# Start of an audio tower kernel: TensorE matmuls on a constant first, pixels copied apart by taps on ScalarE, first clips loaded in two parts

## The diff under test

TensorE gets five matmuls of 128x128 by 128x512 on a tile set to zero ahead of its first real matmul, and one more behind each of the next two. ScalarE copies the samples of the first set apart, one contiguous tile of 256 for each tap (xd), between its copies of the turned samples, and writes the inverse root in the same order (rd), so that VectorE multiplies contiguous operands. The load of the first two clips is split by rows: GpSimd issues the loads of the first eight of each eleven rows when these rows are stored, SyncE those of the last three when all are.

```diff
--- before.py
+++ after.py
@@ -148,6 +148,9 @@
                ("AF", [P, NRING, T1], F32), ("Y23", [P, 2, 3, T1], F32), ("sq23", [P, 4, T1], F32))
 SETS = (("xs", [P, XW], F32), ("XT0", [P, 2, SBLK * P], F32), ("TG", [P, BLK, NTAP], F32),
         ("prod", [P, 2, STEP_T * K0], F32), ("red", [P, 2, STEP_T], F32), ("var0", [P, CH], F32), ("rstd0", [P, CH], F32))
+FRONT = (("xd", [P, K0, CH], F32), ("rd", [P, CH], F32))
+EARLY_ROWS = 8
+WARM = 5
 SET_ROWS = (("S", [P, SR, 2, CH], F32R), ("ps", [P, 3, CH], F32))
 PROLOGUE = (("S0", [P, SR0, 2, CH], F32R), ("Gs", [NTAP, NTAP], F32), ("shifts", [NTAP, SHIFT + BW + 1], F32),
             ("last", [NTAP, BW + 1], F32), ("c0", [P, NTAP], F32), ("c0c", [P, NTAP], F32),
@@ -188,7 +191,8 @@
         at.enter_context(nc.sbuf_tensor(name, [P, size // 4], F32))
 
     with ExitStack() as at:
-        skip(at, "gap3", FIRST_FREE * GS * T3 * 4)
+        lay(at, FRONT)
+        skip(at, "gap3", FIRST_FREE * GS * T3 * 4 - row_bytes(FRONT))
         lay(at, SETS)
     lay(base, BASE)
     with ExitStack() as at:
@@ -304,6 +308,9 @@
         self.w_in = sem("w_in")
         self.const_in = sem("const_in")
         self.ones_set = sem("ones_set")
+        self.warm_set = sem("warm_set")
+        self.apart = sem("apart")
+        self.rd_ready = sem("rd_ready")
         self.ident_in = sem("ident_in")
         self.shifts_set = sem("shifts_set")
         self.gram_steps = sem("gram_steps")
@@ -327,7 +334,7 @@
         self.wsetup = sem("wsetup")
         self.mlp_in = sem("mlp_in")
         self.psetup = sem("psetup")
-        self.r_first = [sem(f"r_first{i}") for i in range(RSLOTS)]
+        self.r_first, self.r_early = sem("r_first"), sem("r_early")
         self.r_in = [sem(f"r_in{i}") for i in range(RSLOTS)]
         self.conv0_done = sem("conv0_done")
         self.h0_high = sem("h0_high")
...
@@ -498,10 +505,10 @@
             store(m)
         rows_stored(sp, 0)
         sp.wait_ge(ones_out, 1)
-        for clip in range(RSLOTS):
-            for first, end, src in ((0, 2 * NTAP, 0), (2 * NTAP, TAPROWS, 0)):
-                rows = scratch[src:src + end - first, clip * T0:(clip + 1) * T0]
-                sp.dma_start(R[first:end, clip, :].bitcast(F32), rows).then_inc(s.r_first[clip], 16)
+        for at, src in ((0, 0), (NTAP, NTAP), (2 * NTAP, 0)):
+            rows = scratch[src + EARLY_ROWS:src + NTAP, 0:RSLOTS * T0]
+            sp.dma_start(R[at + EARLY_ROWS:at + NTAP, :, :].rearrange("k c t -> k (c t)").bitcast(F32), rows)\
+                .then_inc(s.r_first, 16)
         load_x(1)
 
         def step(g, par):
@@ -579,6 +586,11 @@
             nc.gpsimd.tensor_copy(buf[:, :, 0, c, w + 1:w + 2], buf[:, :, 0, c, w:w + 1].bitcast(F32))\
                 .then_inc(a_pads, 1)
 
+        for m in range(EARLY_ROWS - SR0, EARLY_ROWS):
+            pool.wait_ge(row_out(m), 16 * (row_times(m) + 1))
+        for at, src in ((0, 0), (NTAP, NTAP), (2 * NTAP, 0)):
+            rows = scratch[src:src + EARLY_ROWS, 0:RSLOTS * T0]
+            pool.dma_start(R[at:at + EARLY_ROWS, :, :].rearrange("k c t -> k (c t)"), rows).then_inc(s.r_early, 16)
         borders0(0, 0)
 
         def step(g, par):
@@ -624,12 +636,22 @@
                 act.wait_ge(row_out(m), 16 * row_times(m))
             nc.scalar.activation(row_slot(m)[:, 0, :], ps[:, m % 3, :], ACT.Copy).then_inc(high_ready, 1)
 
+        def taken_apart(k):
+            nc.scalar.activation(xd[:, k].rearrange("p (r q) -> p r q", r=4), phases(k), ACT.Copy).then_inc(s.apart, 1)
+
         def roots(group):
             act.wait_ge(inv_ready, group + 1)
-            nc.scalar.activation(rstd0[:, :], var0[:, :], ACT.Sqrt).then_inc(rstd_ready, 1)
-
+            dst, src = (rstd0[:, :], var0[:, :]) if group else \
+                (rd[:, :].rearrange("p (r q) -> p r q", r=4), var0[:, :].rearrange("p (q r) -> p r q", r=4))
+            nc.scalar.activation(dst, src, ACT.Sqrt).then_inc(rstd_ready, 1)
+
+        act.wait_ge(x_in, 16)
         for j in range(NSTEP):
             turned_out(j)
+            if j:
+                taken_apart(j - 1)
+        for k in range(NSTEP - 1, K0):
+            taken_apart(k)
         roots(0)
         for m in range(NTAP):
             high(m)
@@ -746,6 +768,7 @@
             ins.then_inc(wsetup, 1)
             dve.wait_ge(wsetup, count[0])
 
+        nc.vector.memset(W1[:, 0, :].bitcast(F32), 0.0).then_inc(s.warm_set, 1)
         nc.vector.memset(onesC[:, :], 1.0 / P).then_inc(ones_set, 1)
         nc.vector.memset(XT0[ONES:ONES + 32, :, :], 1.0)
         chain(nc.vector.memset(shifts[:, :], 0.0))
@@ -816,9 +839,20 @@
             nc.vector.tensor_tensor(at[:, 1, :], ps[:, m % 3, :], at[:, 0, :].bitcast(F32), ALU.subtract).then_inc(low_ready, 1)
 
         pull(inverse(0), 2)
+        def scale_apart(m):
+            if m == 0:
+                dve.wait_ge(rstd_ready, 1)
+            if m >= 3:
+                dve.wait_ge(low_ready, m - 2)
+            if m < K0:
+                dve.wait_ge(s.apart, m + 1)
+                nc.vector.tensor_tensor(ps[:, m % 3, :], xd[:, m], rd[:, :], ALU.mult).then_inc(scaled, 1)
+            else:
+                nc.vector.tensor_copy(ps[:, m % 3, :], rd[:, :]).then_inc(scaled, 1)
+
         for m in range(NTAP + 1):
             if m < NTAP:
-                scale(m)
+                scale_apart(m)
             if m:
                 low(m - 1)
@@ -974,11 +1008,19 @@
         each_iteration(dve, step)
 
     def tensor(pe, ahead_steps):
+        def busy(n):
+            for _ in range(n):
+                nc.tensor.matmul(bank[3][:, :], W1[:, 0, 0:P], W1[:, 0, :], start=True, stop=True)
+
+        pe.wait_ge(s.warm_set, 1)
+        busy(WARM)
         pe.wait_ge(c0_in, 16)
         pe.wait_ge(ones_set, 1)
         nc.tensor.matmul(bank[4][:, 0:NTAP], onesC[:, :], c0[:, :], start=True, stop=True).then_inc(gram_steps, 1)
+        busy(1)
         pe.wait_ge(gram_steps, 2)
         nc.tensor.matmul(bank[5][0:NTAP, 0:NTAP], c0c[:, :], c0c[:, :], start=True, stop=True).then_inc(gram_steps, 1)
+        busy(1)
         pe.wait_ge(shifts_set, 2)
         pe.wait_ge(gram_out, 1)
         every = Gs[:, :].unsqueeze(1).broadcast_to([NTAP, BLK, NTAP])
@@ -1027,7 +1069,8 @@
             at = clip * 4 + r
             if r == 0:
                 if clip < RSLOTS:
-                    pe.wait_ge(s.r_first[clip], 32)
+                    pe.wait_ge(s.r_first, 48)
+                    pe.wait_ge(s.r_early, 48)
                 else:
                     pe.wait_ge(r_in[slot], 32 * (clip // RSLOTS))
             until(pe, h0_low, at - 3)
```

More of the change, by code:

```diff
@@ L405, in convolutions @@
     ps, S, wraw, wmean, w0, w0k, w0m, w0t, w0p = sb["ps"], sb["S"], sb["wraw"], sb["wmean"], sb["w0"], sb["w0k"], sb["w0m"], sb["w0t"], sb["w0p"]
-    part0, S0 = sb["part0"], sb["S0"]
+    part0, S0, xd, rd = sb["part0"], sb["S0"], sb["xd"], sb["rd"]
     x_in, c0_in, w_in, const_in, ones_set = s.x_in, s.c0_in, s.w_in, s.const_in, s.ones_set
```

## The program it belongs to

```python
def _cnorm(x, g, b):
    m = jnp.mean(x, axis=1, keepdims=True)
    v = jnp.var(x, axis=1, keepdims=True, ddof=1)
    return (x - m) * jax.lax.rsqrt(v + EPS) * g[None, :, None] + b[None, :, None]

def _forward(x, ...):
    h = jax.nn.relu(_cnorm(_conv(x, conv0_w, conv0_b, 5, 3), n0_w, n0_b))
    h = jax.nn.relu(_cnorm(_conv(h, conv1_w, conv1_b, 4, 2), n1_w, n1_b))
    h = jax.nn.relu(_cnorm(_conv(h, conv2_w, conv2_b, 2, 1), n2_w, n2_b))
    h = jax.nn.relu(_cnorm(_conv(h, conv3_w, conv3_b, 2, 1), n3_w, n3_b))
    ...
```

## Where the time went without the edit

| what | value |
|---|---|
| median of 3 runs | 1087.86 us (1086.12 to 1089.09) |
| profiled execution: time, span | 1090.24 us, 1088.4 us |
| PE (TensorE matmul) busy | 1024.2 us (94%), x5100 |
| DVE (VectorE) busy | 733.9 us (67%) |
| ACT (ScalarE) busy | 613.4 us (56%) |
| POOL (GpSimd) busy | 325.8 us (30%) |
| share of the chain that ended last | PE 62%, DVE 17%, issue 6%, DMA 6%, ACT 5% |
| HBM read, written | 54.51 MB, 13.93 MB |

### Profiler output for the unedited kernel

One profiled execution on the slowest core, in us unless ns is written; L12 is line 12 of the kernel. 1 busy time (PEld: TensorE's weight loads), 2 busy tenths in 40 slices (PEclk: granted clock), 3 DMA queues, 4 the chain that ended last, 5 costly groups with the idle time before them and its releaser, 6 DMA issues.

```text
span 1088.4 us, 16138 instructions
## 1 busy us (share of the span) xinstructions
PE 1024.2 (94%) x5100; PEld 795.9 (73%) x5100; DVE 733.9 (67%) x1652; ACT 613.4 (56%) x1159; POOL 325.8 (30%) x753
## 2 busy tenths in 40 slices
PE   6499999999999999999999998989999999899998
PEld 5378777777767877776777786657777777678887
DVE  6757777687786777777666777645334564699982
ACT  2345666566566566666656666644444343476765
POOL 1122244223343222333322230103000513387831
PEclk9699999999999999999999999999999999899998
DMA  2512245313435322434331321102000000122322
GB/s 67 170 31 70 63 134 148 80 43 99 106 91 152 89 55 75 127 107 147 96 82 54 85 79 50 50 13 101 2 1 1 1 2 1 55 62 67 85 75 54
DMA packets 62801, 78.09 MB, mean 72 GB/s; under 512 B 16393, under 2 KB 45100, under 8 KB 60220
## 3 DMA queue, kind: packets, MB, share of 16 engines
q1 hardware_dynamic: 57468, 60.20, 19.2%
q0 software_dynamic: 4960, 16.77, 6.2%
q10 hardware_dynamic: 288, 0.08, 0.0%
HBM read 54.51 MB, written 13.93 MB: 63 GB/s over the span
## 4 chain that ended last, share of the span: by engine, by line
PE 62%; DVE 17%; issue 6%; DMA 6%; ACT 5%; POOL 2%; SPq 1%; DVEq 0%; ACTq 0%; POOLq 0%
PE bank L1052 22%; PE bank L1457 18%; PE bank L1077 5%; DMA RB<-roots 4%; DVE N L859 3%; PE bank L1034 3%; DVE A L878 2%; PE bank L1102 2%; PE bank L1909 2%; DVE A L849 2%; DVE iv L957 2%; PE bank L1013 2%; PE bank L1470 1%; DVE ps L798 1%; DVE A L880 1%
## 5 line engine op out<-in xcount | busy, mean ns | idle before, releaser
L1052 PE MATMUL bank<-A,wc 128*128 128x512 f32 x1536 | 406.9, 399 | 1.9 <-DVE A L849 1.9
L1052 PEld LDWEIGHTS bank<-A,wc 128*128 128x128 f32 x1536 | 286.4, 189 | 78.5 <-issue 15.1
L849 DVE SCALAR_TENSOR_TENSOR A<-bank,A 128x512 fp32r<-128x512 f32 x256 | 171.1, 684 | 117.2 <-ACT A L641 115.1
L641 ACT ACTIVATE A<-bank 128x512 fp32r<-128x512 f32 x256 | 148.9, 598 | 93.1 <-PE bank L1034 89.9
L1457 PE MATMUL bank<-A,R 128*128 128x512 f32 x768 | 184.1, 395 | 4.7 <-ACT Y L1371 4.4
L1457 PEld LDWEIGHTS bank<-A,R 128*128 128x128 f32 x768 | 144.7, 189 | 40.3 <-ACT Y L1371 7.4
L1077 PE MATMUL bank<-A,wc 128*128 128x512 f32 x576 | 153.9, 402 | 15.1 <-DVE A L880 15.1
L1077 PEld LDWEIGHTS bank<-A,wc 128*128 128x128 f32 x576 | 105.8, 188 | 50.3 <-DVE A L880 26.4
L1034 PE MATMUL bank<-R,W 128*128 128x512 f32 x256 | 101.0, 399 | 20.9 <-DMA R<-scratch 20.9
L652 ACT ACTIVATE Y<-bank,bc 128x512 f32<-128x512 f32 x112 | 76.8, 686 | 73.7 <-PE bank L1052 49.3
L556 POOL DMA_DIRECT2D R<-scratch x62 | 33.1, 534 | 255.8 <-PE bank L1034 244.7
(11 more groups left out here) (159 smaller groups left out, 1301.7 us busy)
## 6 DMA issues: line engine op xcount, KB each, us to landing
RB<-roots SPq DMA_DIRECT2D x112, 256.0 KB, 4.1
scratch<-S SPq DMA_DIRECT2D x44, 256.0 KB, 2.5
R<-scratch POOLq DMA_DIRECT2D x62, 176.0 KB, 3.4
GW<-wx SPq DMA_DIRECT2D x64, 129.0 KB, 2.2
R<-scratch POOLq DMA_DIRECT2D x62, 88.0 KB, 3.7
xs<-in_xpad SPq DMA_DIRECT2D x4, 642.5 KB, 6.2
wx<-in_wr SPq DMA_DIRECT2D x1, 2064.0 KB
out<-O SPq DMA_DIRECT2D x16, 128.0 KB, 2.0
```

Source lines behind the costliest of these rows:

```text
L641: nc.scalar.activation(A0[:, slot, 0, r, 1:T1 + 1], P0[r][:, :], ACT.Relu).then_inc(h0_high, 1)
L849: nc.vector.scalar_tensor_tensor(A0[:, slot, 1, r, 1:T1 + 1], P0[r][:, :], 0.0, A0[:, slot, 0, r, 1:T1 + 1].bitcast(F32), ALU.max, ALU.sub ...
L1052: mm = nc.tensor.matmul(conv_bank(g, s)[:, :], wc1[:, w, tap, :], A0[:, s % 2, x, r, o:o + T1], start=(n == 0), stop=(n == 23))
```

## Timing with the edit

Run time went up by 0.65%.

The changed kernel takes 1095.42 us (median of 8 runs, 1091.29 to 1098.81) against 1087.76 us for the kernel before (8 runs, 1085.38 to 1092.89): a ratio of 1.0065 with a 95% interval of 1.0049 to 1.0082, so it is slower, by 5 to 9 us. The forecast was 1083.0 us, faster.

What follows compares the result with a forecast made beforehand. TensorE was taken as the limit from the first conv0 matmul at about 43 us, with a serial chain ahead of it; gains of 2.3 + 1.4 + 1.2 = 4.9 us gave 1083.0 us, range 1079.5 to 1087.0.

Steps and rivals of the forecast that it cites:

- What the front loses or gains comes off the end nearly one for one: Ahead of conv0, the first set's serial preparation: time it loses was expected off the kernel's end nearly one for one.
- The load was to gain 1.2 us: Load behind the last store: 3.71 us to about 2.5 us, if GpSimd's early part lands by then.
- the rival, 1088.5 us: Zeros don't raise the clock, table 1 us later, stores DMA-bound, early loads take their bandwidth; no chance of its own.
- The zero matmuls were to give 2.3 us: Table and quadratic form on TensorE: a raised clock gains net about 3.5 us, of which two thirds were counted.
- the doubt: The zero matmuls may not raise TensorE's clock in time for the table; hence two thirds of 3.5 us.
- 2.4 us for the table: TensorE's table, 4.76 us before, shortens to about 2.4 us if the clock is up when it starts.
- 2.5 us for the quadratic form: With the clock up, it goes at VectorE's 1.14 us a step from its start, giving 2.5 us more.
- 1 us for the zeros: Ahead of the table: seven zero matmuls, about 0.43 us each, put it off by about 1 us.
- The rows were to give 1.4 us: First set's ten rows: contiguous operands gain 1.4 us, as stores on full DMA engines allow only 0.78 us a row.
- VectorE's 2.8 us: VectorE's own gain over ten rows, at 0.66 us a row with contiguous operands, before the stores' DMA limit.
- the sum of 4.9 us: Whole forecast gain: 2.3 us from the clock, 1.4 us from the rows, 1.2 us from the load.

## Looking back

### Why the prediction was wrong

The main cause of the slowdown is the load of the first two clips in two parts. It joins both clips into 33 rows of 16 KB, moves them eight and then three at a time, and lets the first conv0 matmul wait for all of them, where it used to wait for the first clip's 33 rows of 8 KB alone: 9.93 us from the last issue instead of 3.71, conv0 at 48.73 us instead of 42.87. With the old load put back into the changed kernel the time was 1088.45 us, level with before (ratio 0.9992, 0.9975 to 1.0009); with the new load alone in the kernel before it was 1095.09 us (ratio 1.0059, 1.0039 to 1.0079).

Point by point:

- **What the front loses or gains comes off the end nearly one for one.** Right, within what the runs resolve: conv0 5.9 us later gave a median 7.7 us higher, with an interval from 5.3 to 8.9 us (0.49% to 0.82% of 1087.76).
- **The load was to gain 1.2 us, since 3 of each 11 rows were left behind the last store.** This is the step that failed, in sign and size: from the last store's landing to conv0 it took 10.79 us instead of 4.35, a loss of 6.4 us. I sized a load by its bytes. The late part has few bytes, but it goes three rows at a time and behind the early rows. The early part was issued by 38.3 us and was still moving its last rows when the late part's first ones began at 42.1 us. The runs divide the loss up, as the distance from the last store's landing to conv0: old load 4.3 us; the same with a wait for both clips 6.4 us; three DMAs of 11 rows of 16 KB 8.2 us; the DMAs of 8 and of 3 rows 11.3 us; the 8 rows issued early 10.8 us. So the wait for both clips is 2.1 us, the step to rows of 16 KB in DMAs of 11 rows 1.9 us, the step to 8 and 3 rows in a DMA 3.1 us, and the early issue, on which the whole gain was to rest, gives back 0.5 us. These are single traces each, and traces of one and the same load differ by up to 0.5 us, so the last of them may be nothing. The order of the steps matters: with the same 8 and 3 rows, but a DMA and a wait for each clip, the distance was 5.1 us and the time 1090.74 us (ratio 1.0013, 0.999 to 1.0037), so DMAs of few rows cost little where the first clip's rows of 8 KB can go first. There the last row of both clips ended 6.9 us behind the last store's landing, against 9.3 us with the clips joined.
- **The early loads might take the stores' bandwidth (the rival, 1088.5 us).** The rival was too mild, and named the wrong shortage. The last store landed at 37.94 us, 0.6 us sooner than before, and from 46 to 48 us, late in the wait, the DMA engines moved 31 and 21 GB/s. Contention has a part, but with the next set's samples: with these held back the load took 7.7 us instead of 9.9, and the kernel 1092.29 us (ratio 1.0029, 1.0012 to 1.0047). The two-part load alone, without the faster rows and stores, lost as much as the whole change.
- **The zero matmuls were to give 2.3 us, with the clock up when the table starts.** Wrong: the clock was not up. The table took the same 4.76 us, 1.2 us later, and the first four matmuls of the quadratic form the same 1.54 us. With the old load and without the zeros the last store landed 0.8 us sooner than with the old load and the zeros, and the full clock was on record from 17.1 us instead of 16.9. What I had named as the doubt, that the zeros might not raise the clock in time, is what happened, and I gave it too little weight. The sum behind it was off as well: 2.4 us for the table and 2.5 us for the quadratic form, less 1 us for the zeros, are 3.9 us and not 3.5.
- **The rows were to give 1.4 us, less than VectorE's 2.8 us, since the stores fill the DMA engines.** The mechanism held: the product fell from 0.68 to 0.41 us and a row from 0.93 to 0.67 us, but the stores then ran at 338 GB/s and a share of 1.01, and ScalarE waited for one three times. With this part alone (old load, no zeros) the last store landed at 37.45 us instead of 38.52, 1.1 us sooner. The inverse root, written in the new order, took 0.66 us instead of 0.42; I had not counted that.

So the sum of 4.9 us was in truth -0.8 + 1.1 us ahead of the load and -6.4 us in it, by terms from different traces. That is about 6 us lost at conv0, where the trace of the changed kernel shows 5.9.

Not settled: why the 16 KB rows of three 11-row DMAs take 1.7 to 2.0 us each when 8 KB rows take mostly 0.3 to 0.7 us. Those DMAs also cover 11 neighbouring partitions where the old ones cover 22; no run changed the one without the other. The samples beside them are not the whole answer: with these held back, sixteen of the 24 early rows of 16 KB still took 1.5 to 2.1 us each. Not settled either is what fills the 1.5 us between the end of the last row and conv0 in the changed kernel; with the samples held back it is 0.5 us.

### What to carry to other kernels

Cost a DMA by how many rows of its slowest dimension it has and how long each is, not by its bytes alone: here 9 rows of 16 KB, moved three at a time behind 24 others moved eight at a time, landed 9.9 us behind their last issue, and 66 rows of 8 KB in DMAs of 22 and 11 rows 5.0 us behind theirs. When a load is split or joined, look at what its first user waits for: joining two clips made the first matmul wait for the second clip, about 2 us by itself. And read from the trace that a warm-up had raised the clock before counting on it; until then its matmuls are only a delay.

### What the runs showed of the hardware

- Behind the first eight, which took 1.0 to 1.5 us, a row of 16 KB took 1.2 to 2.0 us with the samples loaded beside it. With the samples held back, the next sixteen still took 1.5 to 2.1 us, eight in flight at a time, and only the last six of all, three at a time or fewer, took 0.6 to 1.0 us.
- The last row of the load ended 1.5 us ahead of conv0 with the samples beside it, and 0.5 us ahead of it with the samples held back.
- Five matmuls of 128x512 on zeros from 1.45 us on (2.50 us), two more among small ones up to 5.68 us, and 32 small matmuls behind them were followed by matmuls at the low rate until about 16 us: four matmuls took 1.38 us at 13.99 us and 0.84 us at 16.79 us. The full clock is on record from 16.2 to 18.2 us on in seven kernels with the zeros, and from 16.7 to 17.4 us on in three without.
- Executions of the same kernel differ by up to 9 us here; the two profiled ones differ by 0.27 in the mean granted clock of a 10 us stretch near the end. A spread of 9 us is more than the whole gain of 4.9 us that was forecast, so one execution of each kernel could not have told it.
